# Products of the identity with itself into unused PSUM banks, where TensorE waits at changes of stage

### What is the reference?

```python
x = x + _L0_attn_ref(_layernorm(x), ...)    # W_in, decaying sum over time, W_out, tanh
x = x + _L0_xattn_ref(ctx, _layernorm(x), ...)  # 16 heads of 64, 512 queries, 589 keys
x = x + _L0_ffn_ref(_layernorm(x), ...)     # receptance, squared relu, value
x = x + _L1_attn_ref(_layernorm(x), ...)    # causal, 16 heads of 8, ALiBi
x = x + _L1_xattn_ref(_layernorm(x), ctx, ctx, ...)  # keeps the top 7 of 77 keys
x = x + _L1_ffn_ref(_layernorm(x), ...)     # 32 experts, 6 chosen, and a shared one
```

### What does the change do?

A helper `busy(bank, n)` issues n matmuls of the 128x128 f16 identity with itself, its columns repeated four times (512 columns), into a bank that holds nothing at that point. No one reads the result and no semaphore counts it. Calls are put into the TensorE streams of all blocks, and two waits are added ahead of such calls so that the bank is free (`a_mt`, `c_d`). Everything else is as before.

```diff
--- before.py
+++ after.py
@@ -182,6 +182,12 @@
...
+
+        def busy(bank, n):
+
+            for _ in range(n):
+                mm(psum[:, bank, :].rearrange("p (t c) -> p t c", c=P), identh[:],
+                   identh[:].unsqueeze(1).broadcast_to([P, NT, P]))
 
         x1w = ExitStack()
         xwh = sb(x1w, "xwh", [P, 3, XH * XD], F16)
@@ -399,15 +405,19 @@
                 for b in range(B):
                     ins = nc.tensor.transpose(psum[:, 7, b * C:(b + 1) * C], cln[0:C, b, :], ident[0:C, 0:C])
                 ins.then_inc(c_turned, 1)
+                busy(0, 4)
                 for t in range(B):
                     pe.wait_ge(hT_kept, t + 1)
                     mm(psum[:, 2 + t, :], w_of["L0_attn_W_in"], hTall[:, t, :]).then_inc(u_made, 1)
+                    busy(0, 2)
 
                 pe.wait_ge(wout_ready, 1)
                 for t in range(B):
+                    busy(0, 3)
                     pe.wait_ge(summed, t + 1)
                     mm(psum[:, 2 + t, :], woutg[:], mT[:, t, :]).then_inc(o_made, 1)
                 for t in range(B):
+                    busy(0, 3)
                     pe.wait_ge(tanh_kept, t + 1)
                     turn(2 + t, lambda i: uT[:, t, i * P:(i + 1) * P]).then_inc(y_turned, 1)
 
@@ -1020,11 +1030,14 @@
                 denominators(GROUPS - 1)
                 pe.wait_ge(max_taken, XCH * PAIRS)
                 pe.wait_ge(exp_done, 2 * STEPS)
+                busy(S0 + 1, 20)
                 for j in range(4):
                     make_side(("spread", PAIRS - 4 + j))
                 for j in range(4):
                     out_project(PAIRS - 4 + j)
+                busy(W0, 3)
                 turn_y(B - 1)
+                busy(W0, 8)
 
 
         x1w.close()
@@ -1613,6 +1626,7 @@
                 turn_h(0)
                 receive(0)
                 turn_h(1)
+                busy(VB, 20)
                 value_f(0)
                 receive(1)
                 turn_f(0)
@@ -1633,12 +1647,14 @@
                 turn_f(3)
                 for i in range(NI):
                     max_item(i)
+                    busy(VB, 4 if i >= 2 else 1)
                     if i == 0:
                         make_side(("k", 2))
                     if i == 1:
                         make_side(("v", 0))
                 for i in range(NI, AHEAD):
                     max_item(i)
+                    busy(VB, 5)
                     if i == NI:
                         make_side(("shift", 0))
 
@@ -1660,8 +1676,11 @@
                         values(g, (s - 3) // 2)
                 values(GR - 1, 2)
                 values(GR - 1, 3)
+                pe.wait_ge(a_mt, STEPS)
                 for x in (("o", GR - 1), ("y", B - 1), ("w", B - 1)):
+                    busy(W0, 5)
                     make_side(x)
+                busy(W0, 12)
 
 
         x1_sems[0].close()
@@ -2014,6 +2033,7 @@
 
                 for x in PROLOGUE:
                     make_side(x)
+                    busy(0, 16 if x[0] == "v" else 3)
                 for u in range(3):
                     scores(u)
                 for n in range(STEPS):
@@ -2034,8 +2054,11 @@
                         make_side(x)
                 for g in range(AG):
                     turn_probs(AG * (STEPS - 1) + g)
+                pe.wait_ge(c_d, 3 * STEPS)
                 for x in TAIL:
                     make_side(x)
+                    busy(S0, 2 if x[0] == "pv" else 3)
+                busy(S0, 12)
 
 
         a1_sems[0].close()
@@ -2254,6 +2277,7 @@
 
             @blk.tensor
             def _(pe):
+                busy(ACC, 24)
                 for b in range(B):
                     pe.wait_ge(normed, b + 1)
                     turn(U0 + b, lambda t: hn[:, b * NT + t, :]).then_inc(hT_made1, 1)
```

### What did one profiled run look like?

How to read it: one execution, slowest core, us unless ns; L and a number is a source line. 1 busy time by engine, 2 the same in 40 slices (tenths; PEclk the granted TensorE clock), 3 DMA queues, 4 the chain that set the end, 5 groups by cost and what they waited for, 6 DMA issues and landing times. The chain is left out here.

```text
span 1219.3 us, 17546 instructions
## 1 busy us (share of the span) xinstructions
PE 1059.4 (87%) x6162; PEld 427.0 (35%) x6162; DVE 790.9 (65%) x1602; ACT 622.8 (51%) x1085; POOL 532.3 (44%) x374
## 2 busy tenths in 40 slices
PE   3679999999999999999675889898768886699997
PEld 2223333232323233332232344343335454344443
DVE  6875574656465655583466777676459886856665
ACT  5345554555455545453233665656527654444553
POOL 5216655555665656575420212121227442145554
PEclk9699999999999999999787999999969899889999
DMA  4000000000000000000110000000000000000000
GB/s 155 1 1 1 1 1 1 1 1 1 1 1 1 1 1 1 1 1 1 73 42 5 12 11 9 10 10 9 6 1 1 1 1 1 0 1 10 10 1 18
DMA packets 10850, 12.35 MB, mean 10 GB/s; under 512 B 2005, under 2 KB 9739, under 8 KB 10507
## 3 DMA queue, kind: packets, MB, share of 16 engines
q1 hardware_dynamic: 10763, 11.22, 2.9%
HBM read 8.07 MB, written 1.05 MB: 7 GB/s over the span
## 5 line engine op out<-in xcount | busy, mean ns | idle before, releaser
L600 POOL TENSOR_TENSOR x_acc<-x_acc,x_p 128x1024 f32<-128x1024 f32 (+1 forms) x96 | 226.1, 2355 | 87.4 <-ACT x_p L827 86.2
L677 DVE TENSOR_REDUCE x_pm<-psum 128x2 f32<-128x1024 f32 x128 | 156.6, 1225 | 125.3 <-PE psum L69 125.0
L827 ACT ACTIVATE x_p<-psum 128x512 f32<-128x512 f32 x256 | 138.9, 595 | 159.9 <-PE psum L69 159.9
L69 PE MATMUL psum<-x_p,x_v 128*64 128x512 f32 (+1 forms) x640 | 173.8, 620 | 0.0
L1286 DVE TENSOR_REDUCE a_nm<-psum 128x2 f16<-128x768 f32 (+1 forms) x96 | 101.1, 1053 | 62.0 <-PE psum L69 61.4
L600 POOL TENSOR_TENSOR x_acc<-x_p 128x1024 f32<-128x1024 f32 x32 | 75.2, 2350 | 150.2 <-ACT x_p L827 150.2
L1178 POOL TENSOR_SCALAR_AFFINE_SELECT a_p<-a_p 128x512 f32<-128x512 f32 x64 | 40.9, 639 | 220.4 <-ACT a_p L1462 220.4
L2094 POOL TENSOR_TENSOR moe_hl<-moe_hm,moe_hh 128x512 f16<-128x512 f32 x68 | 79.1, 1163 | 118.6 <-ACT moe_hh L2220 118.6
L1462 ACT ACTIVATE a_p<-psum 128x1024 f32<-128x1024 f32 (+1 forms) x96 | 84.5, 880 | 90.0 <-PE psum L69 88.9
L1779 POOL TENSOR_TENSOR x_e<-x_e,x_ge 128x462 f32<-128x462 f32 (+1 forms) x48 | 50.4, 1057 | 56.8 <-ACT x_e L1909 53.7
L2130 DVE TENSOR_TENSOR moe_th<-psum,moe_sg 128x512 f32<-128x512 f32 x64 | 44.2, 690 | 47.3 <-PE psum L69 47.3
(11 more groups left out here) (383 smaller groups left out, 2220.3 us busy)
## 6 DMA issues: line engine op xcount, KB each, us to landing
ffn_gu<-in_gate_up SPq DMA_DIRECT2D x1, 2176.0 KB, 8.7
a_kbd<-a_kg SPq DMA_DIRECT2D x64, 32.0 KB, 1.8
ffn_dn<-in_down SPq DMA_DIRECT2D x1, 1088.0 KB, 11.1
xall<-in_x SPq DMA_DIRECT2D x4, 256.0 KB, 3.6
out<-xall SPq DMA_DIRECT2D x4, 256.0 KB, 2.3
wT<-in_square SPq DMA_DIRECT2D x1, 704.0 KB, 7.2
xw<-in_L_xattn_Wq SPq DMA_DIRECT2D x1, 512.0 KB, 6.6
xw<-in_L_xattn_Wk SPq DMA_DIRECT2D x1, 512.0 KB, 7.5
```

Source lines behind the costliest of these rows:

```text
L69: return nc.tensor.matmul(o, lhsT, rhs, start=start, stop=stop, skip_group_check=True)
L600: nc.gpsimd.tensor_tensor(dst, first, pr[0:k, c, :, :], ALU.add).then_inc(sum_done, 1)
L677: ins = nc.vector.tensor_reduce(pm[:, g, c, k::2, 0], psum[:, w:w + 2, :], AX.X, ALU.max)
L827: nc.scalar.activation(pr[0:k, c, e, :], psum[0:k, S0 + e, :], ACT.Exp, bias=mcol[0:C, b:b + 1] if c == NT else 0.0).then_inc(exp_done, 1)
```

### What were the times without the change?

| | us |
|---|---|
| median of 3 runs | 1223.11 (1221.59 to 1223.35) |
| the profiled execution, its own time | 1221.03 |
| its span in the trace | 1219.3 |
| TensorE matmul busy | 1059.4 (87%) |
| VectorE busy | 790.9 (65%) |
| ScalarE busy | 622.8 (51%) |
| GpSimd busy | 532.3 (44%) |
| mean granted TensorE clock | 0.951 of full speed |

### What was predicted before the run?

It took TensorE, at a low clock after waits, as what others wait for at block starts. Gains of about 14.5 us less costs of about 6 us: net 8 to 9 us, 1214.5 us, range 1207 to 1222.

### Faster or slower?

The edit hardly moved the run time (+0.47%).

| | before | with the change |
|---|---|---|
| median, us | 1222.64 | 1228.10 |
| lowest and highest, us | 1220.96 to 1227.37 | 1223.83 to 1235.05 |
| ratio to before | | 1.0047 (95% interval 1.0033 to 1.0062) |
| span of the profiled execution, us | 1219.3 | 1227.4 |
| matmul busy, us | 1059.4 | 1104.3 |

The account below looks back on a forecast made before the run.

Parts of the forecast that it names:

- The clock is low after waits, and TensorE then holds the others up: At block starts, TensorE's matmuls after a wait run at 0.65 and 0.64 of full clock, and other engines wait for them.
- Costs of about 6 us: Identity products lengthen the second cross-attention's tail 4 us, delay two block changes perhaps 1 us each, causal tail a few tenths.
- The start of the experts gains 3 us: Start of the experts, transposes and logits ahead of the routing: holding the clock at 2.4 GHz gives back 3 us.
- The feed-forward gains 4 us: Feed-forward: 2.1 us from the first eight matmuls, 1 us from the value product ahead of them, 1 us before it.
- The end of the first cross-attention gains 2 us: End of the first cross-attention: eight spreading products at full clock give back about 2 us.
- The start of the causal attention gains 3 us: Start of the causal attention, part of whose slow stretch is bound by VectorE's maxima: 3 us given back.
- The start of the second cross-attention gains 2.5 us: Start of the second cross-attention: slow work that others wait for, 2.5 us given back.
- Setup: nothing: Setup: no gain, since its identity products lie between real ones.
- The prediction's way to a slower kernel: Clock falls all the same, nothing is given back, 6 us of costs stand alone: 1229 us; slower by over 0.2%, chance 0.09.

### Why was the prediction wrong?

The kernel went from 1222.64 to 1228.10 us, where about 1214.5 us had been forecast. The main cause of the slowdown is the group of identity products in and behind the tail of the second cross-attention, which is the last 13 items of TensorE's stream in that block. With this group alone added the kernel took 1229.25 us against 1223.48 us, and with it alone taken out of the change 1218.81 us, which is faster than before. It costs twice. TensorE runs its stream in order, so the products between the tail's items pushed the real ones back by 4.1 us, and those behind the last item held up the change of block by 1.6 us. And wherever the products behind the last item were there (the full change, this group alone, and the change without its 24 products in the next block), the 32 products that make the experts' routing logits ran at 1.2 GHz and took 6.88 us; wherever they were not, 3.8 to 4.1 us. The one exception had more products laid between the transposes and the logits themselves, and kept the clock at 1.00.

Point by point:

- *The clock is low after waits, and TensorE then holds the others up.* Half right. The clock did come up (0.951 to 0.966 in the mean). But slow matmuls after a wait were often not what the others waited for.
- *Costs of about 6 us: 4 us in the tail, 1 us at each of two changes of block, some tenths in the causal attention's tail.* Right: 4.1 us, 1.6 us and 0.95 us, 6.7 us together. The causal attention's tail ended 0.9 us later in the profile of the change, with a fall of the clock on real work at 878 us, and 0.6 us sooner in that of the change without the tail group, where no such fall came.
- *The start of the experts gains 3 us, with transposes and logits ahead of the routing.* This is the step that failed worst: from the experts' first statistics to their first residual add it took 82.7 us before and 85.8 us with the change, a loss of 3.1 us. The prediction took the clock as low for all of this stretch, from its mean of 0.64 over 15 us. In fact it was 0.51 in the 10 us that hold most of the wait and of the transposes, and 0.93 in the 4 us behind them, nearly all logits. The transposes at the full clock gave nothing, as they then waited for VectorE's normalised tiles (the logits began 8.8 us behind the first statistics before, 8.9 us with the change), and the logits had the full clock already, so there was only their clock to lose. The products put the fall off rather than away: before, the clock fell 1.6 us ahead of the first statistics and was back for the logits; with the change it fell 7.1 us behind them, on the transposes, and stayed low through the logits, ahead of the routing. Six of the 14 us of the miss are here.
- *The feed-forward gains 4 us.* It gained 0.6 us. The first group of eight matmuls went from 5.90 to 3.70 us, but the next step, the value product, waits for VectorE and ScalarE, which normalise the last batch before they square the first one; that did not move (the product began 16.2 us behind the residual add ahead of the block in both kernels). One step of that work, on 128x4 elements, took 4.32 us in both kernels and 0.17 us later on; GpSimd filled a tile for 5.28 us at that time, but whether that is why was not tested. The 20 identity products ended 4.0 us before the value product, the clock fell, and it took 2.07 us again.
- *The end of the first cross-attention gains 2 us.* 1.4 us.
- *The start of the causal attention gains 3 us.* 1.2 us, from the feed-forward's last residual add to the first transposes behind the slow stretch (30.2 us before, 29.0 us with the change). The clock was higher there (0.89 in place of 0.65 from 660 to 675 us), but between the score products TensorE still waited for VectorE's maxima.
- *The start of the second cross-attention gains 2.5 us.* 2.3 us, from its first statistics to the transposes of its second batch (20.1 us before, 17.7 us after). At the residual add ahead of its tail 1.3 us of that was left (122.35 and 121.02 us from the first statistics), and the kernel with the tail's products alone, which has none here, took 121.14 us; so it is not shown that this gain lasts.
- *Setup: nothing.* 0.03 us from the first statistics to its first residual add.

So the costs were sized well, and the gains were about 5.5 us (1.4, 0.6, 1.2 and 2.3 us) where 11.5 us had been forecast for the same four, and the fifth, 3 us, was turned round. The prediction's way to a slower kernel, that the clock falls all the same and gives nothing back, came true in part, in the feed-forward and in the experts' start. That its time for that case, 1229 us, lies near the measured one is luck: some gains did come, and a loss that it did not name made up for them.

There is also a part that no line of the change explains. The measures above add up to 4 us between two profiled executions whose spans lie 8.1 us apart. The first cross-attention's opening, whose instructions are the same in all these kernels, ended 1.7 us later in the profile of the change, and 0.2 us later in that of the change without the tail's products: two low stretches of the clock there lasted 10.2 and 6.8 us, and 6.8 and 3.4 us before. The times of the change spread over 11 us, with its mean granted clock between 0.963 and 0.974. Why the clock falls just there was not settled. Nor was why the products behind the tail's last one leave the logits at the low clock. With the full change the clock fell on the transposes ahead of them; with the tail's products alone, and with the change without its 24 products in the next block, it fell in the wait, 3.4 to 3.5 us behind the first statistics, and did not come back in time. That they go together is seen in one profile of each kernel, and in the medians (without those 15 the kernel took 1222.54 us, 5.6 us less than the change, where the change of block accounts for 1.6 us).

On this the Trainium skill, page "TensorE: Matmul & The Clock Gate", section "Part 1: The HAM clock gate (the "warmup" mystery)", says that the engine is throttled by default, that sustained activity releases the throttle, and that the moment differs from run to run. The traces agree on the last point: in the same instructions of the first cross-attention's opening the clock came back 6.5 us after the first transposes in the kernel before and 9.0 us after them in the kernel with the change. On sustained activity they show a case that goes against it: between 1047 and 1054 us of the kernel with the change matmuls were busy for 7.00 of 7.00 us, and the granted clock stayed at 0.50.

### What carries over to other kernels?

Before filling a wait of TensorE, see that TensorE, not another engine, is what the next step waits for, and that the filler ends when the wait ends. Even then it can do harm: at the experts' start the filler ended 0.9 us before the first transposes, the clock fell 2 us later, and the logits lost 3.0 us. A filler between instructions that already follow each other closely, or ahead of a barrier, costs whatever of it does not fall into waits (here 5.7 us for 47 products that start 0.21 us after one another, some 10 us in all). Read the clock in stretches of a few microseconds before counting on it: a mean over 15 us hid that the most important products already ran at the full clock.

### What did the runs show of the hardware?

- The granted clock fell with TensorE in flight most of the time: in the kernel with the change it was 1.00 from 1036 to 1045 us, with 7.31 of 9.00 us busy, and 0.50 from 1047 us on, in a row of f32 products of 32 columns each with a weight load before it. In the kernel before it fell at 1045.9 us, near the end of such a row, with matmuls busy for 4.00 of the 4.00 us until 1046 us.
- Such products did not bring it back in 6.88 us. It was back among the 512-column products behind them: those took 0.60 to 0.63 us each up to the one at 1058.53 us, and 0.39 us at 1058.96 us.
- A run of 16 f32 transposes went ahead of its return in the kernel before: it was 0.50 from 1034 to 1042 us and 0.93 from 1042 to 1046 us, and only transposes had run from 1038.69 us until then. The same 16 transposes did not bring it back in the kernel with the tail's products alone: it was 0.50 from 1044 to 1055 us, and they ran from 1044.78 us.
